# Batch 1's q and k, and the second layer's modulation, moved ahead of batch 0 in a fused transformer block

**Profile.** How to read it: one execution, slowest core, us unless ns; L and a number is a source line. 1 busy time by engine, 2 the same in 40 slices (tenths; PEclk the granted TensorE clock), 3 DMA queues, 4 the chain that set the end, 5 groups by cost and what they waited for, 6 DMA issues and landing times.

```text
span 557.2 us, 19345 instructions
## 1 busy us (share of the span) xinstructions
PE 524.9 (94%) x6408; PEld 463.3 (83%) x6408; DVE 421.1 (76%) x1632; ACT 316.1 (57%) x666; POOL 340.6 (61%) x348
## 2 busy tenths in 40 slices
PE   3778899999999999999999999999999999999998
PEld 3767688787787887887878878779999999999997
DVE  4547788898989899899899898747665676666753
ACT  4316577677667777778777777683343222442240
POOL 4739798889889889889999888761112111121100
PEclk9959999999999999999999999999999999999999
DMA  8685876876876876877787485000000010000101
GB/s 289 179 161 104 167 116 146 176 131 124 171 143 111 173 152 104 162 171 114 170 174 120 109 168 80 3 2 20 19 19 19 19 38 19 19 19 19 38 21 39
DMA packets 38892, 56.05 MB, mean 101 GB/s; under 512 B 4742, under 2 KB 31692, under 8 KB 38860
## 3 DMA queue, kind: packets, MB, share of 16 engines
q1 hardware_dynamic: 37360, 53.53, 46.8%
q10 hardware_dynamic: 1500, 2.13, 1.7%
HBM read 34.63 MB, written 20.99 MB: 100 GB/s over the span
## 4 chain that ended last, share of the span: by engine, by line
PE 85%; DMA 5%; DVE 4%; issue 3%; ACT 2%; SPq 1%; DVEq 0%; POOL 0%; ACTq 0%
PE trans_ps L1054 11%; PE attn_ps L1070 10%; PE scores_ps L1038 10%; PE job_y L985 5%; PE attn_ps L985 5%; PE attn_ps L986 5%; PE attn_ps L987 5%; PE job_y L986 4%; PE job_y L987 4%; PE scores_ps L985 4%; PE scores_ps L987 4%; PE scores_ps L986 4%; PE job_y L994 3%; DMA stack<-qk_parts 2%; DVE shifted L805 2%
## 5 line engine op out<-in xcount | busy, mean ns | idle before, releaser
L356 POOL TENSOR_TENSOR shifted<-shifted,row_max 128x512 f32<-128x512 f32 x256 | 260.6, 1044 | 45.1 <-DVE row_max L805 44.7
L805 DVE CUSTOM_DVE_ANT_0 shifted<-scores_ps,bias 128x256 f32<-128x256 f32 x512 | 186.4, 420 | 42.3 <-PE scores_ps L1038 38.9
L1054 PE MATMUL trans_ps<-ident,shifted 64*128 64x64 f32 x2048 | 86.9, 224 | 4.3 <-issue 2.2
L1054 PEld LDWEIGHTS trans_ps<-ident,shifted 64*128 64x128 f32 x2048 | 78.6, 139 | 10.4 <-issue 10.1
L351 POOL TENSOR_TENSOR ln_rs<-ln_ve,minus_half 128x2 f32<-128x2 f32 x32 | 22.4, 701 | 102.9 <-DVE ln_ve L692 102.9
L510 ACT ACTIVATE more_probs<-trans_ps 128x512 f32<-128x512 f32 x128 | 69.6, 599 | 24.8 <-PE trans_ps L1054 24.7
L510 ACT ACTIVATE probs_t<-trans_ps 128x512 f32<-128x512 f32 x128 | 69.4, 597 | 25.1 <-PE trans_ps L1054 23.7
L1038 PE MATMUL scores_ps<-stack 49*128 49x256 f32 x512 | 65.4, 331 | 13.3 <-DMA stack<-qk_parts 9.8
L462 ACT ACTIVATE hT<-job_y,mod 128x256 f32<-128x256 f32 x32 | 16.3, 562 | 103.6 <-PE job_y L994 103.5
L1038 PEld LDWEIGHTS scores_ps<-stack 49*128 49x128 f32 x512 | 40.0, 187 | 35.9 <-issue 27.9
L985 PE MATMUL attn_ps<-w_hi,gelu_hi 128*128 128x256 f32 x240 | 68.3, 284 | 0.0
(11 more groups left out here) (179 smaller groups left out, 1271.8 us busy)
## 6 DMA issues: line engine op xcount, KB each, us to landing
stack<-qk_parts SPq DMA_DIRECT2D x186, 128.0 KB
qk_parts<-qk SPq DMA_DIRECT2D x30, 512.0 KB, 6.0
tokens<-in_x_dram SPq DMA_DIRECT2D x16, 256.0 KB, 5.0
out_dram<-result SPq DMA_DIRECT2D x15, 256.0 KB, 2.1
probs_t<-in_L_cond_Wmlp_dram SPq DMA_DIRECT2D x1, 1024.0 KB, 8.1
stack<-pad_scores SPq DMA_DIRECT2D x64, 4.0 KB
result<-in_L_cond_Wmlp_dram SPq DMA_DIRECT2D x4, 256.0 KB, 5.8
shifted<-in_L_cond_Wqkv_dram SPq DMA_DIRECT2D x1, 768.0 KB, 7.2
```

Source lines behind the costliest of these rows:

```text
L356: pool.tensor_tensor(s, s, row_max[:, u, :].unsqueeze(2).to_broadcast([P, 2, S]), ALU.subtract).then_inc(shift_done, 1)
L805: dve.tensor_tensor_reduce(out=shifted[:, u % 8, qt], in0=scores_ps[SCORE_BANKS[u]][:, qt], in1=bias[:, qt], scale=1.0, scalar=-FLT_MAX, o ...
L1054: last = pe.transpose(trans_ps[half][:, k, (2 * kt + qt) * 64:(2 * kt + qt + 1) * 64], shifted[rows, 2 * (p % 4) + k, qt, kt * P:(kt + 1) ...
```

**Timings so far.**

| quantity | value |
|---|---|
| time, median of 3 runs | 558.93 us (558.11 to 561.26) |
| the profiled execution, its own time | 559.07 us |
| its span in the profile | 557.2 us |
| PE, share of the span | 94% |
| DVE (VectorE) | 76% |
| POOL (GpSimd) | 61% |
| ACT (ScalarE) | 57% |

**Reference program.**

```python
h = _adaln(x, t_vec, Wss1, bss1)                      # x: (16, 256, 256), float32
qkv = _linear(h, Wqkv, bqkv).reshape(B, L, 3, nh, hd) # 16 heads of 16
...
scores = jnp.einsum('bhqd,bhkd->bhqk', q, k) / jnp.sqrt(jnp.asarray(hd, x.dtype))
scores = scores + attn_mask + attn_bias
scores = jnp.where(key_padding_mask[:, None, None, :], big_neg, scores)
w = jax.nn.softmax(scores, axis=-1)
attn_out = jnp.einsum('bhqk,bhkd->bhqd', w, v)
...
x = x + _linear(attn_out, Wproj, bproj)
h2 = _adaln(x, t_vec, Wss2, bss2)
m = _linear(jax.nn.gelu(_linear(h2, Wmlp1, bmlp1), approximate=False), Wmlp2, bmlp2)
return x + m
```

**Patch.** TensorE makes k of batch 1 (`k_tiles(1, job_x)`) and the second layer's modulation right behind q of batch 1 and ahead of batch 0's first scores. ScalarE rounds q and k of batch 1 between its loads of the first and of the second part of batch 0's stack; VectorE splits both there, and adds the modulation's bias. SyncE issues the two stores of batch 1's q and k behind the load of x of batch 3, ahead of the loads of a part of the second MLP weight and of x of batch 4. No other batch is treated otherwise than before.

```diff
@@ sync @@
-            def next_stack(b):
+            def save_both(b):
                 sp.wait_ge(q_split, 2 * b + 2)
                 sp.nop(nofuse=True)
                 save_side(b, Q_LO)
                 sp.wait_ge(k_split, 2 * b + 2)
                 sp.nop(nofuse=True)
                 save_side(b, K_HI)
+
+            def next_stack(b, saved=False):
+                if not saved:
+                    save_both(b)
                 for t in range(2):
                     sp.wait_ge(scores_ready, UNITS * (b - 1) + HALF * (t + 1))
...
             load_first(sp, 0)
             load_x(3)
+            save_both(1)
             load_w2(0)
             load_x(4)
-            next_stack(1)
+            next_stack(1, saved=True)
@@ scalar @@
-            load_first(act, 1)
+            act.wait_ge(first_saved[0], 32)
+            load_rows(act, 0, 0, 1)
+            act.wait_ge(qkv_bias_ready, 1)
+            round_q(1)
+            round_k(1, job_x)
+            load_rows(act, 0, 1, 1)
             act.wait_ge(consts_ready, 1)
             install_v(0, 0)
-            act.wait_ge(qkv_bias_ready, 1)
-            round_q(1)
             normalize_x(2, 2)
...
-                    if s == (0 if k_ps is job_y else 3) and nxt:
-                        round_k(b + 1, k_ps)
+                    if s == 0 and nxt and prev:
+                        round_k(b + 1, job_y)
@@ vector @@
             split_q(1)
+            split_k(1, job_x)
             shift_of(2)
+            add_mod_bias(1)
...
-                    if s == (0 if k_ps is job_y else 3) and nxt:
-                        split_k(b + 1, k_ps)
+                    if s == 0 and nxt and prev:
+                        split_k(b + 1, job_y)
...
-                    if s == 1 and not prev:
-                        add_mod_bias(1)
@@ tensor @@
             q_tiles(1)
+            pe.wait_ge(v_evacuated, 1)
+            k_tiles(1, job_x)
+            pe.wait_ge(qkv_bias_sum, 1)
+            modulation(1, ld_wss2)
             pe.wait_ge(consts_ready, 1)
             pe.wait_ge(ones_placed, 16 * 4)
...
-                    if s == 0 and not prev:
-                        pe.wait_ge(qkv_bias_sum, 1)
-                        modulation(1, ld_wss2)
                     if s == 1 and nxt:
                         v_tiles(b + 1, job_y)
-                    if s == 2 and not prev:
-                        pe.wait_ge(v_evacuated, 1)
-                        k_tiles(1, job_x)
```

More of the change, by code:

```diff
@@ L590, in batch @@
             def batch(b, odd, prev=True, prev2=True, nxt=True, nxt2=True, nxt3=True, chunk=None, chunk_next=None,
-                      w2_part=None, k_ps=job_y):
+                      w2_part=None):
                 for s in range(PAIRS):
-                    if s == (0 if k_ps is job_y else 3) and nxt:
-                        round_k(b + 1, k_ps)
+                    if s == 0 and nxt and prev:
+                        round_k(b + 1, job_y)
                     if s == 1 and prev:
@@ L623, in batch @@
                         round_weights(w2_raw, w2_hi[:, 2 * w2_part:2 * w2_part + 2])
-            batch(0, 0, prev=False, prev2=False, k_ps=job_x)
+            batch(0, 0, prev=False, prev2=False)
             act.wait_ge(qkv_bias_ready, 2)
@@ L879, in split_h2, with batch @@
                 split_modulated(c)
-            def batch(b, prev=True, prev2=True, nxt=True, nxt2=True, nxt3=True, chunk=None, chunk_next=None, k_ps=job_y):
+            def batch(b, prev=True, prev2=True, nxt=True, nxt2=True, nxt3=True, chunk=None, chunk_next=None):
                 for s in range(PAIRS):
@@ L921, in batch @@
                         normalize(b - 1, 1)
-            batch(0, prev=False, prev2=False, k_ps=job_x)
+            batch(0, prev=False, prev2=False)
             batch(1, prev2=False)
```

**Estimate beforehand.** Batch 0 was taken as bounded by a chain through memory, batch 1's store and reload, then by VectorE and GpSimd. Gain 57.4 - 51 = 6.4 us, less 0.5 us: 558.9 - 5.9 = 553.0 us, range 549.8 to 556.3 us.

**Effect.** The kernel now needs 0.51% less time.

| | before | after |
|---|---|---|
| median of 17 executions | 559.05 us | 557.67 us |
| lowest to highest | 556.64 to 561.26 us | 551.97 to 558.90 us |
| ratio after / before, 95% interval | | 0.9949 (0.9933 to 0.9964) |
| profiled execution, its span | 559.07, 557.2 us | 558.47, 556.6 us |

What follows compares the result with a forecast made beforehand.

Steps and rivals of the forecast that it cites:

- the 5.9 us that were forecast: Whole kernel: batch 1 starting 6.4 us sooner, less 0.5 us, taking 558.9 us to 553.0 us; faster had chance 0.83.
- The store of batch 1 is over before batch 0 is half done, so the reload waits only for the first eight heads' scores: In batch 0: batch 1's store, 3.0 us, leaves the path; the eighth head's scores, which free the reload, come at 41.5 us.
- VectorE waits for x of batch 3 until 37.0 us: In batch 0: this load stays where it was, so VectorE's wait of 2.7 us still ends at 37.0 us.
- The feared collision with the two stores of 512 KB: Ahead of batch 0: stores share DMA engines with loads, VectorE's wait grows some 6 us, no gain; same time had chance 0.13.
- From there batch 0 is paced by VectorE and GpSimd: In batch 0 after 37.0 us: GpSimd takes 1.0 us a head, 16 heads a batch, resuming near 38.5 us.
- The reload needs some 9.5 us, so batch 1 starts near 51 us: End of batch 0: reload takes some 9.5 us from 41.5 us, so batch 1 starts near 51 us instead of 57.4.
- The modulation's 3.5 us come off the path: Start of batch 0: modulation moves into TensorE's wait for batch 0's stack, taking its 3.5 us off the path.
- Behind that the gain is kept: From batch 1 on: TensorE sets the pace as before, so the gain of 5.9 us stays to the end.
- the 0.5 us taken off for GpSimd: Start of batch 1: GpSimd is behind, its last heads open until about 55 us, so 0.5 us is taken off the gain.

**Why the prediction was wrong: TensorE at 1.2 GHz was left out of the path.**

**The main cause.** The change took batch 1's store and reload off batch 0's path, as forecast, and what came forward in their place was TensorE at 1.2 GHz. In the profile of the changed kernel the granted clock was 0.50 from 31.9 to 52.1 us, and TensorE worked without a pause from 39.78 to 51.06 us. This is the stretch from the scores of batch 0's fourth step to those of its seventh. With unused matmuls in the wait ahead of batch 0 and in its first three steps the clock stayed at 2.4 GHz, the same stretch took 7.10 us instead of 11.28, batch 1 started at 51.45 us instead of 56.04, and the kernel took 0.9909 of the time before instead of 0.9949; with the first three steps alone filled it took 0.9904. The unused matmuls compute nothing that the kernel needs, so what they gave it is the clock. With the clock held, the gain is 5.1 of the 5.9 us that were forecast.

**The change runs at two levels.** Of its 27 executions 11 had a mean clock of 0.987 or more and a median of 553.9 us; 16 had 0.985 or less and a median of 558.3 us, though two of these took only 555.5 us. The first group's 553.9 us are 0.991 of the 559.05 us before, as much as the filled kernels reached. The 557.67 us of the result are the median of such a mix. One mean of the clock is no exact measure, since it doesn't say at which moment the clock was low: with only the wait ahead of batch 0 filled, two executions at 0.991 took 556.8 and 557.1 us.

**Step by step.**
- "The store of batch 1 is over before batch 0 is half done, so the reload waits only for the first eight heads' scores": right. SyncE began to issue the reload's first part at 40.65 us, against 41.5 forecast, and TensorE began batch 1 with no wait for its stack.
- "VectorE waits for x of batch 3 until 37.0 us": right, it was 36.4 us. The feared collision with the two stores of 512 KB didn't come: that wait was 2.15 us, against 2.69 before.
- "From there batch 0 is paced by VectorE and GpSimd": this is the step that failed. It holds at 2.4 GHz only. With the gaps filled VectorE was busy for 7.01 and GpSimd for 7.10 of 7.10 us in the stretch named above. At 1.2 GHz TensorE was the slower one, and VectorE and GpSimd waited for it. The page before showed the low clock in its third slice, and the forecast took no row of it.
- "The reload needs some 9.5 us, so batch 1 starts near 51 us": the reload didn't decide it. In the kernel with the gaps filled batch 1 started at 51.45 us, close to the 51 us forecast, but with no wait for its stack; the DMA engines had been idle since 48 us, about 8 us after the reload was issued. What set the start was VectorE and then TensorE, so that the figure fits is luck.
- "The modulation's 3.5 us come off the path": at most a part of them. With k and the stores early and the modulation left in batch 0 the kernel took 556.86 us, 0.9943 of the time before, no different from the whole change within about 0.3%. In its profile the modulation ran from 32.06 us at 1.2 GHz while VectorE worked on the first scores and then waited 1.68 us for x of batch 3; the scores of the fourth step came 1.19 us later than in the changed kernel.
- "Behind that the gain is kept": at the high clock yes. With the wait ahead of batch 0 filled, in an execution at 552.29 us, batches 1 and 2 both started 6.51 us sooner than before, and nothing of the 0.5 us taken off for GpSimd showed. At the low clock TensorE waited 0.75 us more for batch 2's stack, and of 1.34 us gained at batch 1 there were 0.50 left at batch 2.

**Why the clock cost less before.** The kernel before was also at 1.2 GHz, from about 28.7 to 42 us. With its wait filled by 50 unused matmuls, and its mean clock at 0.988 to 0.997, it took 0.9998 of its time (0.9977 to 1.0018), where the changed kernel gained 0.4% by its fillers. In the filled kernel's profile VectorE waited for x of batch 3 until 36.25 us, and the store and reload of batch 1 followed it and ended last, with a wait of 2.62 us for the stack. Batch 1 started 2.04 us sooner there than in the profile before, and the unfilled kernel's own times also rose as its mean clock fell, from 557.4 and 558.4 us at 0.988 to 560.5 us and more at 0.982 or less. So the low clock wasn't free before; a transfer behind it hid most of it, and the change took that transfer away.

**When the clock fell.** In the kernel before it fell at about 28.7 us, within a wait of 6.55 us, and in the changed kernel at about 31.9 us, right behind a wait of 3.23 us. "TensorE: Matmul & The Clock Gate" in the Trainium skill, Part 1 ("The HAM clock gate"), says that the gate sets TensorE's clock by how busy it has been of late, half speed when it hasn't. These two profiles agree; two others show no such lull: in the kernel before with its wait filled the clock fell at 44.1 us, when TensorE had been busy for 6.13 of 6.27 us, and with the changed kernel's first three steps filled it was low from 24.3 to 27.6 us, behind 7.3 us without a pause. The same part of the page says that the stretch at the low clock differs from run to run of one kernel. The runs agree: the changed kernel had mean clocks of 0.975 to 0.990. The page puts the penalty of the ramp at under 1% of a typical kernel; 558.3 - 553.9 = 4.4 us is 0.8% here, and larger than the 2.9 us that were to be judged.

**What stays open.** What decides the moment at which the clock falls and comes back. The mean clocks of the two kernels were nearly alike, 0.9837 and 0.9845, so it isn't shown that the change by itself keeps the clock low for longer. Gaps of 0.6 to 1.6 us in TensorE's steps 0 to 2 looked like the reason; but with the modulation put back, which kept TensorE busy for 7.51 us on end, the clock still stayed low to 52.1 us, and with only the wait ahead of batch 0 filled the median was 556.77 us, 0.9949 of the time before. Of the changed kernel's variants, only the two with the steps filled had all their executions at 0.988 or more, and these are four each.

**What to carry to other kernels.**

- When a change shortens a chain through memory, take TensorE's time in that stretch at the clock that its rows show, and ask whether it would be the next bound at 1.2 GHz: a stretch that a transfer mostly hid before may lie open after the change.
- Where a kernel's times fall in two groups, list them beside the mean granted clock before explaining the median. A few matmuls of no use, placed in TensorE's gaps, test for the clock cheaply, and filling the wait in the kernel before as well tells whether the clock mattered there too. Two profiles are two executions: compare the mean clocks of many before saying that a change moved the clock.
- Work that is moved off a path gives less than its length where it ran beside another engine's wait: here 3.5 us moved gave no more than 1 or 2 us.

**What the runs showed of the hardware.**

The clock stayed at 1.2 GHz for 20.2 us in which TensorE was busy for 17.0 us, 11.28 us of them without a pause; with the modulation left in batch 0 it stayed low for another 13.1 us (12.0 us busy) behind 7.51 us without a pause. In the kernel before it rose at about 42 us, when TensorE had worked for 10.4 us without a pause. It also fell in stretches in which TensorE was busy, as told above. The modulation's 16 small products (16 columns each) show that narrow matmuls also follow the clock. They took 1.86 us in the changed kernel at 2.4 GHz, 3.59 us in the kernel before at 1.2 GHz.

```profile
26.42 1.86 PE L1124 MATMUL attn_ps<-siluT,more_probs 128*128 128x16 f32 x16
```

```profile
32.51 3.59 PE L1116 MATMUL attn_ps<-siluT,more_probs 128*128 128x16 f32 x16
```
